# Attention logits against 20 keys, taken as differences to the first key's, with masks by bank and the last tile in halves

### What does this kernel compute?

```python
vcq = concatenate([v, q_exp], -1); self_feat = vcq @ W_self.T + b_self
output = self_feat
for d in range(2):
    A = (adj if d == 0 else swapaxes(adj, 1, 2))[:, :, :20, :]      # 11 labels
    cond, vb = A.sum(-1), A @ w_bias + b_bias
    kv = self_feat[:, :20]
    aff = einsum('bnhd,bmhd->bnhm', heads(self_feat @ Wq[d].T + bq[d]), heads(kv @ Wk[d].T + bk[d])) / sqrt(32)
    aff = where(cond[:, :, None, :] > 0, aff, -9e15) + vb[:, :, None, :]
    w = softmax(aff, -1)                                            # over the 20 keys
    output += einsum('bnhf,hgf->bnhg', einsum('bnhm,bmf->bnhf', w, kv), Wout[d]) + bout[d]
out = v + relu(output)
```

### Which lines change?

The folded table holds, for each head and direction, 19 columns instead of 20: those of key m minus that of key 0 (`keyblk` is formed from `keys_sb` as a difference). A bank has 304 columns, and the table, `rep` and the constants shrink alike. Key 0's logit is then its label bias under its cap (`base0`, once in four tiles), which VectorE copies into the softmax's buffer for each group (`first_keys`). The mask of a tile is two instructions, one a bank, and the second tile's first chunk of matmuls is ordered by bank, each bank waiting for its own mask. In the last group the second tile's matmuls go bank by bank, ahead of the transposes of the group before; its mask, softmax and transposes run in two halves of the heads, and `finish` of the group before moves behind them.

```diff
+NK = NG - 1
+DK = ND * NK
+HK = H * DK
+HALFK = HK // 2
...
-                if first == 0:
+                if first == 0 and k == 0:
                     free(pe, masked, t)
+                if first == 0 and k == 1:
+                    for h in range(2):
+                        if h == 0:
+                            pe.wait_ge(half_masked, g + 1)
+                        else:
+                            pe.wait_ge(masked, t)
+                        for a, m in ((sh, t_hi), (sh, t_lo), (sl, t_hi)):
+                            mm(lgP[:, h, 0:HALFK], a[:, 0, ns], m[:, b, 0, h * HALFK:(h + 1) * HALFK],
+                               a is sh and m is t_hi, False)
+                    first = 1
...
-                            mm(lgP[:, h, 0:HALF], a[:, c, ns], m[:, b, c, h * HALF:(h + 1) * HALF],
+                            mm(lgP[:, h, 0:HALFK], a[:, c, ns], m[:, b, c, h * HALFK:(h + 1) * HALFK],
...
-                    last = mm(lgP[:, h, 0:HALF], vbT[0:VK, k, :], rep[0:VK, b, h * HALF:(h + 1) * HALF], False, True)
+                    last = mm(lgP[:, h, 0:HALFK], vbT[0:VK, k, :], rep[0:VK, b, h * HALFK:(h + 1) * HALFK], False, True)
+                    if h == 0:
+                        last.then_inc(half_done, 1)
                 last.then_inc(lg_done, 1)
+
+            def last_logits(h):
+
+                t = NT - 1
+                b = B - 1
+                ns = slice(P, 2 * P)
+                if h == 0:
+                    pe.wait_ge(masked, t)
+                for c in range(KC):
+                    for a, m in ((sh, t_hi), (sh, t_lo), (sl, t_hi)):
+                        mm(lgP[:, h, 0:HALFK], a[:, c, ns], m[:, b, c, h * HALFK:(h + 1) * HALFK],
+                           c == 0 and a is sh and m is t_hi, False)
+                mm(lgP[:, h, 0:HALFK], vbT[0:VK, 1, :], rep[0:VK, b, h * HALFK:(h + 1) * HALFK], False, True)\
+                    .then_inc(end_done, 1)
...
+                if g == NSG - 1:
+                    continue
                 logits(2 * g + 1, 0, 1)
...
-            for t in (NT - 2, NT - 1):
-                turned(t, 0)
-                turned(t, 1)
-            values(NSG - 1)
+            last_logits(0)
+            last_logits(1)
+            turned(NT - 3, 0)
+            turned(NT - 3, 1)
+            values(NSG - 2)
+            turned(NT - 2, 0)
+            turned(NT - 2, 1)
+            turned(NT - 1, 0)
+            turned(NT - 1, 1)
+            values(NSG - 1, 0, NBLK // 2)
+            values(NSG - 1, NBLK // 2, NBLK)
...
+                nc.vector.tensor_tensor(base0[:, n % 2, :, :],
+                                        vb[:, :, :].rearrange("p t (d m) -> p t d m", m=NG)[:, :, :, 0],
+                                        cap[:, n % 2, :, :].rearrange("p t (d m) -> p t d m", m=NG)[:, :, :, 0],
+                                        ALU.min).then_inc(base0_ready, 1)
+
+            def first_keys(g):
+
+                n = 2 * g // TPG
+                dve.wait_ge(base0_ready, n + 1)
+                free(dve, w_ready, g)
+                s = 2 * g % TPG
+                nc.vector.tensor_copy(
+                    both.rearrange("p (k e d m) -> p k e d m", k=2, d=ND, m=NG)[:, :, :, :, 0],
+                    base0[:, n % 2, s:s + 2, :].unsqueeze(2).to_broadcast([P, 2, H, ND])).then_inc(base_set, 1)
...
+            def mask_half(k, t, h):
+
+                n = t // TPG
+                return nc.vector.tensor_tensor(
+                    logit[k][:, h * HALF:(h + 1) * HALF].rearrange("p (a d m) -> p a d m", d=ND, m=NG)[:, :, :, 1:NG],
+                    lgP[:, h, 0:HALFK].rearrange("p (a d m) -> p a d m", d=ND, m=NK),
+                    cap[:, n % 2, t % TPG, :].rearrange("p (d m) -> p d m", m=NG)[:, :, 1:NG].unsqueeze(1)
+                    .to_broadcast([P, H // 2, ND, NK]), ALU.min)
+
             def mask(t):
 
-                n = t // TPG
+                dve.wait_ge(cap_ready, t // TPG + 1)
+                free(dve, w_ready, t // 2)
+                dve.wait_ge(half_done, t + 1)
+                if t % 2 == 0:
+                    mask_half(0, t, 0).then_inc(half_masked, 1)
+                else:
+                    mask_half(1, t, 0)
                 dve.wait_ge(lg_done, t + 1)
-                dve.wait_ge(cap_ready, n + 1)
-                free(dve, w_ready, t // 2)
-                nc.vector.tensor_tensor(
-                    logit[t % 2].rearrange("p (a h n) -> p a h n", a=2, n=DM),
-                    lgP[:, :, 0:HALF].rearrange("p a (h n) -> p a h n", n=DM),
-                    cap[:, n % 2, t % TPG, :].unsqueeze(1).unsqueeze(1).to_broadcast([P, 2, H // 2, DM]),
-                    ALU.min).then_inc(masked, 1)
+                mask_half(t % 2, t, 1).then_inc(masked, 1)
 
             soft = both.rearrange("p (g m) -> p g m", m=NG)
             NS = H * ND
+            NH = NS // 2
...
+            def half_gs(h):
+                return slice(NS + h * NH, NS + (h + 1) * NH)
+
+            def half_mask(h):
+
+                dve.wait_ge(end_done, h + 1)
+                dve.wait_ge(cap_ready, NGR)
+                mask_half(1, NT - 1, h).then_inc(end_masked, 1)
+
+            def half_max(h):
+
+                dve.wait_ge(base_set, NSG)
+                dve.wait_ge(end_masked, h + 1)
+                nc.vector.tensor_reduce(mx[:, half_gs(h)], soft[:, half_gs(h), :], AX_X, ALU.max).then_inc(end_max, 1)
+
+            def half_shift(h):
+
+                dve.wait_ge(end_max, h + 1)
+                nc.vector.tensor_tensor(soft[:, half_gs(h), :], soft[:, half_gs(h), :],
+                                        mx[:, half_gs(h)].unsqueeze(2).to_broadcast([P, NH, NG]),
+                                        ALU.subtract).then_inc(end_shifted, 1)
+
+            def half_total(h):
+
+                dve.wait_ge(end_exp, h + 1)
+                nc.vector.tensor_reduce(den[:, half_gs(h)], soft[:, half_gs(h), :], AX_X, ALU.add).then_inc(end_den, 1)
+
+            def half_weigh(h):
+
+                dve.wait_ge(end_den, h + 1)
+                nc.vector.reciprocal(rden[:, half_gs(h)], den[:, half_gs(h)]).then_inc(end_rden, 1)
+                dve.wait_ge(end_rden, h + 1)
+                es = slice(h * H // 2, (h + 1) * H // 2)
+                nc.vector.tensor_tensor(
+                    w_both[:, 1, es, 0:DM].rearrange("p e (d m) -> p e d m", d=ND),
+                    logit[1][:, h * HALF:(h + 1) * HALF].rearrange("p (e d m) -> p e d m", d=ND, m=NG),
+                    rden[:, half_gs(h)].rearrange("p (e d) -> p e d", d=ND).unsqueeze(3)
+                    .to_broadcast([P, H // 2, ND, NG]), ALU.mult).then_inc(half_ready, 1)
...
+            nc.vector.scalar_tensor_tensor(keys_sb[:, :, :, :].rearrange("p c b m -> p c (b m)"), kP, SCALE,
+                                           bk_s[:, :].unsqueeze(2).to_broadcast([P, ND * KC, N20]),
+                                           ALU.mult, ALU.add).then_inc(keys_set, 1)
+            dve.wait_ge(keys_set, 1)
             for h in range(HC):
                 r = slice(h * DH, (h + 1) * DH)
-                nc.vector.scalar_tensor_tensor(keyblk[r, :, h, :, :].rearrange("p c b m -> p c (b m)"), kP[r], SCALE,
-                                               bk_s[r, :].unsqueeze(2).to_broadcast([DH, ND * KC, N20]),
-                                               ALU.mult, ALU.add).then_inc(key_ready, 1)
+                nc.vector.tensor_tensor(keyblk[r, :, h, :, :], keys_sb[r, :, :, 1:NG],
+                                        keys_sb[r, :, :, 0:1].to_broadcast([DH, ND * KC, B, NK]),
+                                        ALU.subtract).then_inc(key_ready, 1)
...
+                first_keys(g)
                 mask(2 * g)
...
-                    shift(NSG, 0, 1)
-                    zero_flags(g)
-                    total(NSG, 0, 1)
-                    weigh(NSG, 0, 1)
+                    break
                 if g >= 1:
                     finish(g - 1)
                 mask(2 * g + 1)
-                if g == NSG - 1:
-                    shift(NSG + 1, 1, 2)
-                    total(NSG + 1, 1, 2)
-                    weigh(NSG + 1, 1, 2)
-                else:
-                    shift(g + 1, 0, 2)
-                    row_flags(g + 1)
-                    zero_flags(g)
-                    self_lo(g + 1, 0)
-                    if g == 0:
-                        consts_lo(1, 1)
-                    total(g + 1, 0, 2)
-                    self_lo(g + 1, 1)
-                    weigh(g + 1, 0, 2)
+                shift(g + 1, 0, 2)
+                row_flags(g + 1)
+                zero_flags(g)
+                self_lo(g + 1, 0)
+                if g == 0:
+                    consts_lo(1, 1)
+                total(g + 1, 0, 2)
+                self_lo(g + 1, 1)
+                weigh(g + 1, 0, 2)
+
+            shift(NSG, 0, 1)
+            last_flags(0)
+            half_mask(0)
+            half_max(0)
+            total(NSG, 0, 1)
+            weigh(NSG, 0, 1)
```

(95 more changed lines are left out.)

### Where does the old version spend its time?

How to read it: one execution, slowest core, us unless ns; L and a number is a source line. 1 busy time by engine, 2 the same in 40 slices (tenths; PEclk the granted TensorE clock), 3 DMA queues, 4 the chain that set the end, 5 groups by cost and what they waited for, 6 DMA issues and landing times.

```text
span 325.0 us, 6450 instructions
## 1 busy us (share of the span) xinstructions
PE 312.6 (96%) x2618; PEld 282.4 (87%) x2618; DVE 250.1 (77%) x408; ACT 139.3 (43%) x251; POOL 77.7 (24%) x74
## 2 busy tenths in 40 slices
PE   8999999999999999999999999999999999999944
PEld 4878979689999999999999999898989898989932
DVE  6975995978688787888688868786979597938781
ACT  4751832453526252616261626262625344443321
POOL 3038000312053203420253024402431151202000
PEclk9999999999999999999999999999999999999995
DMA  7998062027050525043413523160408050301011
GB/s 238 398 399 318 3 223 96 3 72 279 27 196 2 221 87 185 12 148 160 130 67 103 204 80 118 61 246 31 165 2 305 0 197 3 129 2 67 0 65 67
DMA packets 15552, 41.47 MB, mean 128 GB/s; under 512 B 1921, under 2 KB 2209, under 8 KB 15522
## 3 DMA queue, kind: packets, MB, share of 16 engines
q1 hardware_dynamic: 15522, 41.05, 35.1%
HBM read 32.48 MB, written 8.39 MB: 126 GB/s over the span
## 4 chain that ended last, share of the span: by engine, by line
PE 90%; DVE 5%; DMA 2%; issue 1%; ACT 1%; SPq 1%; DVEq 0%
PE lgP L273 42%; PE sP L273 33%; PE trP L340 9%; PE trP L273 4%; DMA xT<-in_xT 2%; PE trP L329 1%; DVE den L729 1%; DVE mx L712 1%; DVE area_c L748 1%; DVE keyblk L835 1%; SPq L204 1%; DVE area_a L699 0%; DVE sl L690 0%; ACT xh L513 0%; DVE area_a L714 0%
## 5 line engine op out<-in xcount | busy, mean ns | idle before, releaser
L273 PE MATMUL lgP<-t_hi,sh 128*128 128x320 f32 x256 | 65.6, 338 | 0.8 <-DVE sl L690 0.2
L273 PE MATMUL sP<-xh,w_hi 128*128 128x256 f32 x256 | 62.7, 283 | 0.3 <-ACT xh L513 0.3
L273 PE MATMUL sP<-xh,w_lo 128*128 128x256 f32 x256 | 62.6, 283 | 0.0
L273 PE MATMUL lgP<-t_hi,sl 128*128 128x320 f32 x256 | 58.3, 309 | 0.0
L273 PE MATMUL lgP<-t_lo,sh 128*128 128x320 f32 x256 | 58.1, 308 | 0.0
L528 ACT ACTIVATE sh<-sP 128x512 fp32r<-128x512 f32 x32 | 18.9, 597 | 87.7 <-PE sP L273 85.7
L536 ACT ACTIVATE area_c<-trP 106x512 f32<-106x512 f32 x64 | 36.4, 595 | 46.0 <-PE trP L340 46.0
L273 PEld LDWEIGHTS lgP<-t_hi,sh 128*128 128x128 f32 x256 | 40.1, 189 | 11.7 <-issue 7.0
L273 PEld LDWEIGHTS sP<-xh,w_hi 128*128 128x128 f32 x256 | 48.8, 191 | 0.9 <-ACT xh L513 0.8
L273 PEld LDWEIGHTS sP<-xh,w_lo 128*128 128x128 f32 x256 | 48.8, 191 | 0.1
L273 PEld LDWEIGHTS lgP<-t_lo,sh 128*128 128x128 f32 x256 | 42.7, 188 | 0.0
(11 more groups left out here) (129 smaller groups left out, 442.6 us busy)
## 6 DMA issues: line engine op xcount, KB each, us to landing
out<-area_c SPq DMA_DIRECT2D x32, 256.0 KB, 2.3
adj_sb<-in_adj SPq DMA_DIRECT2D x8, 880.0 KB, 6.2
xT<-in_xT SPq DMA_DIRECT2D x11, 512.0 KB, 4.0
xn<-in_xn SPq DMA_DIRECT2D x8, 512.0 KB, 6.9
area_b<-in_xn SPq DMA_DIRECT2D x8, 512.0 KB, 4.7
area_b<-in_xT SPq DMA_DIRECT2D x5, 512.0 KB, 4.6
area_c<-in_wkT SPq DMA_DIRECT2D x8, 256.0 KB, 6.8
area_b<-in_wq SPq DMA_DIRECT2D x8, 256.0 KB, 8.7
```

Source lines behind the costliest of these rows:

```text
L273: return nc.tensor.matmul(o, a, b, start=start, stop=stop, skip_group_check=True)
```

### What were the times without the change?

| | before |
|---|---|
| median of 3 runs | 327.67 us (327.31 to 329.25) |
| the profiled execution: its time, its span | 326.81 us, 325.0 us |
| TensorE busy | 312.6 us (96%) |
| VectorE busy | 250.1 us (77%) |
| ScalarE busy | 139.3 us (43%) |
| chain that ended last, on TensorE: logits (lgP) / self features and values (sP) / transposes (L340) | 42% / 33% / 9% |

### What was expected?

TensorE was taken to bound the kernel up to the last group, then a chain of softmax steps. From 327.7 us: columns -5.5, end -5, new waits +1.5, setup +0.5 gave 319.2 us, range 315.5 to 323.5 us.

### Faster or slower?

Change in run time: -3.7%.

The changed kernel takes 315.50 us (median of 4 runs, 315.0 to 316.36) against 327.49 us before: a ratio of 0.9625, with a 95% interval of 0.9589 to 0.9661, or 12.0 us less.

What follows compares the result with a forecast made beforehand.

Steps and rivals of the forecast that it cites:

- the waits: Group hand-over between VectorE and TensorE: VectorE's slack is nearly used up, adding 1.5 us of new waits over the kernel.
- The columns' rate: TensorE's logit matmuls: 0.41 ns a column, so 304 columns save 0.17 us a tile, 5.5 us over 32 tiles.
- the fear that VectorE would run out of slack: VectorE's chain from finish to weights: 0.48 us slack nearly gone, TensorE's side 0.2 us shorter, the mask 0.1 us longer.
- The first-key copies: VectorE, each group: the copies fall into its idle time, 2.59 us in the period read, and add nothing.
- The end: Last group's first-tile logits to last finish: 17.3 us becomes about 12.5 us by reordering and overlapping halves, some 5 us less.
- The setup: Before the first logits: the extra key step costs some 0.5 us.
- The way to a slower kernel: Each half mask costs nearly the whole's 0.83 us: period about 0.6 us longer, about 332 us; slower by over 1%: 0.03.

### Why was the prediction wrong on the amount?

The forecast was 319.2 us, 8.5 us less, with a range of 315.5 to 323.5 us. The median of 315.50 us lies on the lower bound, and the ratio of 0.9625 on the 327.67 us that the forecast started from gives 315.4 us, just outside. The direction was right; the gain came out larger than the sum.

**The main cause of the measured gain.** Two parts of it were forecast: 304 instead of 320 columns on the bounding engine, and a shorter end. The third part was not: the mask released bank by bank, so that TensorE starts on a PSUM bank of the next tile's logits when VectorE has masked that bank and not both. It is what carried the gain past the forecast. Taken one after the other, the three are worth about the same. The masks by bank, put alone into the kernel before, brought it from 327.55 to 323.66 us, 3.9 us. With the columns added, which is the changed kernel with the old end put back, it took 319.54 us, 4.1 us less, and with the new end 315.50 us, 4.0 us less again. The columns' share depends on that order: alone, with the mask in two instructions that both wait for the whole tile, they brought nothing, 328.77 us against 327.55. The same is seen in the period, the time from one group to the next, which fell from 16.88 to 16.29 us: it is 16.57 us with the masks by bank alone, 16.87 us with the columns alone, and 16.30 us with both.

**The step that failed: the waits.** The prediction allowed 1.5 us of new waits as VectorE's slack ran out, and counted no old one that would go. In the two profiled executions this term is a gain: 8.3 us less between the first logits and the last group's first mask, of which 31 tiles x 0.173 us = 5.4 us are columns, leave 2.9 us of waits removed. With that in place of the 1.5 us, the forecast's own sum gives 314.8 us. TensorE had stood 0.28 us a group behind the whole mask once its eight transposes of the softmax weights were out (1.08 us from their start to the next logits, 0.80 us when each bank waits for its own mask). The prediction never looked at that gap; the profile's list of waits does not have it, and it shows only in the distance between starts. A new wait did come, but it is small: 0.06 us a group, at the third of the four chunks of the first tile's logits, where TensorE waits for the second low part of the self features.

**The columns' rate: right, and not sufficient.** The forecast read 0.41 ns a column, 0.173 us a tile, and that came out: a pair of matmuls, one a bank, starts every 0.28 us instead of 0.29. The Trainium skill, "TensorE: Matmul & The Clock Gate", section "Back-to-back issue gap", gives the isolated gap of a matmul of N columns at the upper clock as N / 2.4 + 2.5 ns, and an estimate from it is 6.7 ns for 16 columns and 129 ns for 304. The slope agrees with the trace (about 7 ns for 16 columns), while the level here is some 10 ns higher (140 ns between starts at 304 columns). What did not follow was that the saving stands for itself. With the columns alone, half the chain that ended last lay on VectorE, and a maximum over half the keys, which only takes 0.67 us off VectorE, lowered the period from 16.87 to 16.69 us and the time from 328.77 to 324.26 us. The same cut in the kernel before left its period at 16.88 us. So the fear that VectorE would run out of slack was sound for the columns by themselves; the masks by bank bought it back. With 304 columns the period is 16.87 us when both half masks start behind the whole tile, 16.59 us when the first starts behind its bank, and 16.29 us when TensorE also waits for one bank at a time.

**The first-key copies: free, but in another gap.** The forecast put them at nothing because VectorE idles 2.59 us ahead of a finish. They stand elsewhere, between the softmax weights and the first tile's mask, where the kernel before idled for 0.48 us; at 0.23 us a copy they fit there.

**The end: about right.** 17.3 us from the end of the last group's first logits to the last finish became 12.6 us, with 12.5 estimated; that is 4.7 us less, and 4.0 us by the time with the old end put back. The estimate counted steps taken away and overlapped; it did not name the clock, which has a share in the gain. Before, TensorE idled for 4.6 us ahead of its last transposes and then ran at a granted clock of 0.50 (1.2 GHz): eight transposes took 1.97 us, 0.88 at full clock some 12 us earlier, and the last 32 value matmuls 2.04 us, 1.02 mid-kernel. That is 2.1 us of slow clock, and the old end put back into the changed kernel has the same two times. The new end leaves TensorE no idle stretch of over 0.8 us there, and the granted clock stays at 1.00.

**The setup: right in sum.** The difference of the keys made that step 3.1 us long instead of 2.0, and the stretch from the first fold to the first logits got 0.57 us shorter with its smaller tables: 0.5 us net, as forecast.

**The way to a slower kernel.** It would have needed each half mask to cost nearly what the whole did, 0.8 us. The halves take 0.47 us each and 0.86 us together, against 0.82.

### What carries over to other kernels?

Where two engines pass one buffer back and forth, one nearly always busy and the other with little slack, price the loop and not the engine: take 5% off the columns of the busy engine's largest product and the other engine may hold the period where it was, as it did here. Then look for the hand-over that both stand on; releasing a buffer in the parts in which it is written and read shortened the loop here, and let the other saving through. Read such waits from the distance between the starts of neighbours, since modelled ends can hide one in every turn, 0.28 us here.

### What did the runs show of the hardware?

Two half masks of 304 columns back to back on VectorE took 0.86 us though each takes 0.47: the second begins 0.08 us ahead of the first one's end. With 320 columns a half, 640 in all as in the whole mask, the two took 0.89 us against 0.82, so that cutting the instruction in two cost 0.07 us. The Trainium skill, "VectorE: DVE Perf Modes", section "The TRN2 errata — SBUF-src ops pay a fixed extra latency per instruction", gives (N + 151) / 0.96 ns for an fp32 addition of two tensors; an estimate from it is 474 ns for 304 elements, near the 470 ns seen for one half. For the two it is 948 ns if they do not overlap, and the trace shows that they do.

A hold-back of TensorE cost more than the start was late: with the columns alone the third chunk came 0.10 us late, and its first pair took 0.39 us instead of 0.28. In the changed kernel that pair starts on time and takes 0.34 us.

The first load of `xT` took 5.30 to 6.42 us over the profiled executions, with the same code ahead of it, and the first logits move with it. From its landing to them 38.8 us pass with 20 keys and 39.3 to 39.4 us with the differences, in all executions but one: with the masks by bank alone it was 40.3 us, and there the granted clock stood at 0.69 and 0.74 in the stretches of 10 to 13 and 13 to 16 us (1.00 in the kernel before). Single spans are compared only behind that point.
